# A query projection as a job of its own, with new orders for the engines of an attention block

### What does this kernel compute?

```python
xn = _layernorm(x, axis=-1)                       # x is (2, 2048, 256)
q = (xn @ wq).reshape(Bx, Sx, 16, 16)
k = (xn @ wk).reshape(Bx, Sx, 4, 16)
v = (xn @ wv).reshape(Bx, Sx, 4, 16)
q = _apply_rope(q, cos, sin)
k = _apply_rope(k, cos, sin)
...
scores = jnp.einsum('bshd,bthd->bhst', q, k) * scale
scores = jnp.where(causal[None, None, :, :], scores, jnp.float32(-jnp.inf))
attn = jax.nn.softmax(scores, axis=-1)
out = jnp.einsum('bhst,bthd->bshd', attn, v).reshape(Bx, Sx, Dx) @ wo
...
y = jnp.real(jnp.fft.ifft(jnp.einsum('bnd,do->bno', jnp.fft.fft(xn, axis=-1), w), axis=-1))
return x + out + y + bias
```

### Which lines change?

The job "k" now makes the key projection alone and takes the bank; a new job "q" makes the query projection into the same bank, later in PE's queue, and signals ScalarE and VectorE. The wait for the query weights moves to "q". The string PLAN and the string BANKS are new as a whole, so that the jobs of all engines stand in another order and use other banks. The one-element exponential on ScalarE (T) and its tile are removed. Each kind of job computes what it did; the number of halves of "b" done as pairs ("B") goes from 26 pairs to 19. In each direction the string of digits is cut here to its first line.

```diff
@@ -51,16 +51,16 @@
 
 
     PLAN = (
-        "SNXSttkuNvXRLtStkmmuRmNOmvXaHLFaaSttmmmmaaNakaRsdaaXbbubasbHbattaLabakaRbbBppMmmsabbHubabaBmmabababb"
-        "ppabLbdevsbabbbapbbapppbabbeepabbambabbpaabbbpppabbamvepaabbbppaamsmpabbbappbabbappBabbppaBabpbbabpa"
-        "BpppaBbappaabeesbbabpabBapeebbbbappbTabBbbppBaaeBBesebbBapppabbbapppabbbappbbbabbpabbbappabbbapbbbap"
-        "paBbappbbapbaBBppppseeBBbbppppeBbbbbeBBbbpppbbBBepppeBbbpppBbbpppBBbbpppppppeeee"
+        "NStNtkuXvSqXtONtkqRLmSmmmuHRXavLttaaFakNXmmmmSqaaaLsdHbRbaadabbasmtaBatmaabbkaBqaaRmmspbbbbapppaHbbu"
+        "aabbbpppbaBsepBbbaabbpppaabbbpppabbaLbbppbbaabvemabbBmesaabbppppabbbapbbammeababppbbabaBpbbabbbbppaB"
+        "ppabbpbbaaesMeaabbpuaabbpbbpaBappBabppbaBbapppbbaabbppababbpseevbbbbaeppaBabpppbaabeebabbbpbabbabpba"
+        "bpbabbppbbabbapbbabbbbpppeesBbbBpppppeBbbBpppbbbbbbbbeebbBbbppppBbbbbpppppeBbbBpppppppeeee"
     )
     BANKS = (
-        "0123456013425601345620123401562340156234501602316045162301456234015601345260123645016201356412034560"
...
+        "0120001201345012325634012563401345601025634156023410256013420563412012563456123124356012345623401456"
...
     )
     EPS = 1e-5
     LOWEST = -3.0e38
@@ -121,7 +121,8 @@
             ends += [("out", b)] if ends_block(n) else []
         jobs = {
             "t": [("t", c, d) for c in range(NC) for d in range(KC)],
-            "k": [("qk", c) for c in range(NC)],
+            "k": [("k", c) for c in range(NC)],
+            "q": [("qk", c) for c in range(NC)],
             "u": [("vT", c) for c in range(NC)],
             "v": [("v", c) for c in range(NC)],
             "m": [(k, c, p) for c in range(NC) for p in range(PAIRS) for k in ("ks", "qs")],
@@ -138,7 +139,6 @@
             "H": [("high", c) for c in HI_ACT],
             "L": [("low", c) for c in range(NC)],
             "O": [("tables",)],
-            "T": [("table",)],
             "F": [("fold",)],
             "M": [("residual",)],
         }
@@ -160,11 +160,13 @@
                 job = ("both", job[1])
             kind = job[0]
             done_s = len(set(s_at.values()))
-            if letter in "tkuvmabBpsed":
+            if letter in "tkquvmabBpsed":
                 pe.append(job)
             if kind == "mix":
                 take(("out", LAST), 1)
-            elif letter in "tkuvmbsed" and job != ("out", LAST):
+            elif kind == "k":
+                take(("qk", job[1]), 1)
+            elif letter in "tuvmbsed" and job != ("out", LAST):
                 take(job, 1)
             elif letter in "aB":
                 take(job, PAIRS)
@@ -179,7 +181,7 @@
                 dve.append(job)
             if letter in "SR" or letter == "X" and job[1] < LATE:
                 dve.append(job)
-            if letter in "TH":
+            if letter == "H":
                 act.append(job)
             if letter == "L":
                 (pool if job[1] in LO_POOL else dve).append(job)
@@ -258,7 +260,6 @@
         var = sb("var", [P, NC * CT], fp32)
         power = sb("power", [P, NC * CT], fp32)
         rstd = sb("rstd", [P, NC * CT], fp32)
-        scrap = sb("scrap", [P, 1], fp32)
         pmax = sb("pmax", [P, STEPS, 2, CT, 8], fp32)
         smax = sb("smax", [P, 2, 2 * CT], fp32)
         spart = sb("spart", [P, 2, 4 * CT], f32r)
@@ -595,12 +596,8 @@
                     high_parts(job[1])
                 elif job[0] == "d1":
                     copy_first(job)
-                elif job[0] == "d2":
+                else:
                     copy_mix(job)
-                else:
-
-                    act.wait_ge(S["rstd_ready"], 1)
-                    nc.scalar.activation(scrap[:, :], rstd[:, 0:1], ACT.Exp)
 
         @block.vector
         def _(dve):
@@ -747,12 +744,11 @@
                     last = nc.tensor.transpose(bank[:, i * P:(i + 1) * P], x_tile(c * CT + i)[:, d * P:(d + 1) * P], ident[:, :])
                 last.then_inc(S["s_full"], 1)
 
-            def project_kq(job):
+            def project_keys(job):
 
                 c = job[1]
                 pe.wait_ge(S["wk_in"], 16)
-                pe.wait_ge(S["wq_in"], 16)
-                bank = free_bank(job)
+                bank = free_bank(("qk", c))
                 w = CH // 2
                 for d in range(KC):
                     pe.wait_ge(S["s_free"], S_AT["t", c, d] + 1)
@@ -761,6 +757,13 @@
                             to = m * HALF + a * GW
                             mm(bank[to:to + GW, 0:w], wk_sb[:, d, m * GW:(m + 1) * GW], xnT[:, d, c * CH + a * w:c * CH + (a + 1) * w],
                                start=(d == 0), stop=(d == KC - 1), tile_position=(0, to))
+
+            def project_queries(job):
+
+                c = job[1]
+                pe.wait_ge(S["wq_in"], 16)
+                bank = bank_at(job)
+                w = CH // 2
                 for p in range(PAIRS):
                     for d in range(KC):
                         own = xnT[:, d, c * CH:(c + 1) * CH].rearrange("k (t s) -> k t s", t=CT)[:, :, 0:QT]
@@ -952,8 +955,10 @@
             for job in PE_ORDER:
                 if job[0] == "t":
                     to_xnT(job)
+                elif job[0] == "k":
+                    project_keys(job)
                 elif job[0] == "qk":
-                    project_kq(job)
+                    project_queries(job)
                 elif job[0] == "vT":
                     project_v(job)
                 elif job[0] == "v":
```

More of the change, by code:

```diff
@@ L53, in attention_fourier_block @@
     PLAN = (
-        "SNXSttkuNvXRLtStkmmuRmNOmvXaHLFaaSttmmmmaaNakaRsdaaXbbubasbHbattaLabakaRbbBppMmmsabbHubabaBmmabababb"
-        "ppabLbdevsbabbbapbbapppbabbeepabbambabbpaabbbpppabbamvepaabbbppaamsmpabbbappbabbappBabbppaBabpbbabpa"
-        "BpppaBbappaabeesbbabpabBapeebbbbappbTabBbbppBaaeBBesebbBapppabbbapppabbbappbbbabbpabbbappabbbapbbbap"
-        "paBbappbbapbaBBppppseeBBbbppppeBbbbbeBBbbpppbbBBepppeBbbpppBbbpppBBbbpppppppeeee"
+        "NStNtkuXvSqXtONtkqRLmSmmmuHRXavLttaaFakNXmmmmSqaaaLsdHbRbaadabbasmtaBatmaabbkaBqaaRmmspbbbbapppaHbbu"
+        "aabbbpppbaBsepBbbaabbpppaabbbpppabbaLbbppbbaabvemabbBmesaabbppppabbbapbbammeababppbbabaBpbbabbbbppaB"
+        "ppabbpbbaaesMeaabbpuaabbpbbpaBappBabppbaBbapppbbaabbppababbpseevbbbbaeppaBabpppbaabeebabbbpbabbabpba"
+        "bpbabbppbbabbapbbabbbbpppeesBbbBpppppeBbbBpppbbbbbbbbeebbBbbppppBbbbbpppppeBbbBpppppppeeee"
     )
     BANKS = (
-        "0123456013425601345620123401562340156234501602316045162301456234015601345260123645016201356412034560"
-        "3601245360123645023164501235642013456234015640123405634012560123456234012563401235640123456034012563"
-        "4123405612340560123450162345601236450123456034561205634012563401562013456201342560134562340123564015"
-        "6234015623401562340156234015623401562340156234012563401325640123456012"
+        "0120001201345012325634012563401345601025634156023410256013420563412012563456123124356012345623401456"
+        "0123012456013256342015601234010563421051206345601234655601234015620134256010342560120341562340156234"
+        "0125634012563040123456401562356014256340120356124056301243562453012645230162560134230145623456012534"
+        "6201562345601234560123012563401256012304561230412356401235645016234011"
     )
```

### What did one profiled run look like?

How to read it: one execution, slowest core, us unless ns; L and a number is a source line. 1 busy time by engine, 2 the same in 40 slices (tenths; PEclk the granted TensorE clock), 3 DMA queues, 4 the chain that set the end, 5 groups by cost and what they waited for, 6 DMA issues and landing times.

```text
span 149.0 us, 4912 instructions; the slowest of 8 cores (147.4 to 149.0 us)
## 1 busy us (share of the span) xinstructions
PE 141.1 (95%) x2052; PEld 99.1 (66%) x2052; DVE 110.2 (74%) x167; ACT 101.3 (68%) x203; POOL 63.7 (43%) x116
## 2 busy tenths in 40 slices
PE   5997998999999999999999999999999999999981
PEld 5953485776666676676676576666766777677750
DVE  2646979999989997999998999965999971120021
ACT  3025366732939877885786955997887898999900
POOL 7812150569996999447007500192047010470000
PEclk9999599999999999999999999999999999999999
DMA  4799999400000000000000001000100000010001
GB/s 138 172 255 295 292 276 319 117 4 2 2 5 2 4 4 2 4 0 4 0 7 0 4 0 36 5 7 0 37 4 0 4 4 2 4 37 4 4 0 35
DMA packets 7077, 7.81 MB, mean 52 GB/s; under 512 B 1040, under 2 KB 5776, under 8 KB 7056
## 3 DMA queue, kind: packets, MB, share of 16 engines
q1 hardware_dynamic: 7056, 7.51, 17.8%
HBM read 6.92 MB, written 0.52 MB: 50 GB/s over the span
## 4 chain that ended last, share of the span: by engine, by line
PE 81%; DVE 6%; DMA 5%; issue 2%; ACT 2%; SPq 2%; POOL 1%; DVEq 0%; POOLq 0%
PE psO L885 23%; PE ps L837 15%; PE ps L853 12%; PE ps L868 5%; DMA x_sb<-x_keys 5%; PE ps L939 3%; PE ps L762 3%; PE ps L930 3%; PE ps L747 2%; PE ps L767 2%; PE ps L900 2%; PE ps L840 1%; PE ps L808 1%; PE ps L919 1%; PE ps L909 1%
## 5 line engine op out<-in xcount | busy, mean ns | idle before, releaser
L663 DVE TENSOR_REDUCE pmax<-ps 128x2 f32<-128x1024 f32 (+1 forms) x64 | 71.0, 1154 | 4.0 <-PE ps L837 2.1
L837 PE MATMUL ps<-k_st,q_st 64*128 64x512 f32 (+3 forms) x160 | 34.9, 428 | 0.7 <-ACT q_st L516 0.6
L853 PE MATMUL ps<-q_st,k_st 64*128 64x512 f32 (+3 forms) x108 | 26.6, 398 | 0.0
L532 ACT ACTIVATE prob<-ps 128x512 f32<-128x512 f32 (+3 forms) x44 | 21.4, 535 | 5.4 <-PE ps L853 4.9
L837 PEld LDWEIGHTS ps<-k_st,q_st 64*128 64x128 f32 x160 | 16.3, 186 | 8.1 <-issue 3.1
L532 ACT ACTIVATE x_sb<-ps 128x512 f32<-128x512 f32 (+3 forms) x36 | 17.4, 548 | 2.3 <-PE ps L853 2.1
L885 PE MATMUL psO<-prob,v_sb 128*17 128x128 f32 (+3 forms) x576 | 18.4, 265 | 0.0
L853 PEld LDWEIGHTS ps<-q_st,k_st 64*128 64x128 f32 x108 | 14.3, 185 | 4.5 <-issue 1.4
L885 PEld LDWEIGHTS psO<-prob,v_sb 128*17 128x17 f32 x576 | 13.2, 97 | 5.7 <-issue 3.4
L448 POOL TENSOR_SCALAR x_sb<-x_sb 128x256 f32<-128x256 f32 x12 | 4.8, 402 | 25.4 <-ACT x_sb L532 19.9
L540 ACT ACTIVATE prob<-ps 128x1024 f32<-128x1024 f32 x14 | 14.2, 1036 | 1.9 <-PE ps L868 1.9
(11 more groups left out here) (94 smaller groups left out, 249.4 us busy)
## 6 DMA issues: line engine op xcount, KB each, us to landing
x_sb<-x_keys SPq DMA_DIRECT2D x3, 512.0 KB, 8.0
turns<-rope SPq DMA_DIRECT2D x4, 256.0 KB, 6.2
turns<-rope SPq DMA_DIRECT2D x8, 128.0 KB, 6.8
w<-w_freq SPq DMA_DIRECT2D x1, 516.0 KB, 7.9
x_sb<-x_keys SPq DMA_DIRECT2D x2, 256.0 KB, 3.0
dft_sb<-dft SPq DMA_DIRECT2D x1, 512.0 KB, 8.1
xo<-x_own SPq DMA_DIRECT2D x1, 512.0 KB, 9.8
out_rows<-xo SPq DMA_DIRECT2D x4, 128.0 KB, 1.7
```

Of the source, the lines that this page charges most:

```text
L532: nc.scalar.activation(prob_slot(g)[:, h, 0:w], bank[:, 0:w], ACT.Exp).then_inc(S["s_free"], 1)
L663: nc.vector.reduce_max(flat[:, :, at], two[:, :, 0:w], AX.X).then_inc(S["a_free"], 1)
L837: last = mm(two[:, h, at:at + w], q_st[half(h), p, b * CT + t, :, :].rearrange("j r q -> j (r q)"), k_st[half(h), p, first:first + w], sta ...
L853: mm(bank[:, 0:R * w], k_st[half(h), p, t * P:(t + 1) * P], q_st[half(h), p, b * CT + s0 // QT:(b + 1) * CT, :, :].rearrange("j t r q -> j ...
```

### How fast was the old version?

| what | before |
|---|---|
| time of three runs, us | 151.66 (151.54 to 151.75) |
| span of the profiled execution (core 0), us | 149.0 |
| spans of all cores, us | 147.4 to 149.0 |
| TensorE (PE) busy | 141.1 us, 95% |
| VectorE (DVE) busy | 110.2 us, 74% |
| ScalarE (ACT) busy | 101.3 us, 68% |
| GpSimd (POOL) busy | 63.7 us, 43% |
| busy from 60 to 80 us: PE, DVE, ACT | 19.89, 19.45, 15.06 of 20 us |
| busy from 80 to 100 us: PE, DVE, ACT | 20.00, 17.87, 15.13 of 20 us |
| busy from 120 to 130 us: PE, DVE, ACT | 10.00, 2.86, 8.98 of 10 us |
| busy from 130 to 140 us: PE, DVE, ACT | 10.00, 1.03, 9.91 of 10 us |
| TensorE's granted clock from 16 to 20 us | 0.63 of full speed |
| share of PE in the chain that ended last | 81% |
| share of DVE in that chain | 6% |

### What was expected?

TensorE was taken to bound the kernel, with VectorE close behind. Of 1.3 us saved (0.1 at the start, 0.6 odd runs, 0.6 changes of kind) about half gets through: 0.7 us less, 150.9 us, range 149.4 to 152.3 us.

### Faster or slower?

The kernel now needs 0.58% more time.

The changed kernel takes 152.41 us (median of 20 runs; the kernel before 151.69 us, also of 20). The ratio is 1.0058, with a 95% interval of 1.0038 to 1.0079: about 0.9 us slower. (Three of the 20 runs, of 153.76, 154.31 and 164.57 us, are in a slower, disturbed state, and the ratio leaves such runs out.)

The account below looks back on a forecast made before the run.

Parts of the forecast that it names:

- The start stays as it is: At the start: the second chunk's transposes still wait for its normalised rows, so little moves; 0.1 us counted.
- the query projection behind the values only moves idle time: At the start: work ahead of the second chunk's rows fits in the time before them whatever its order.
- the 0.1 us that I counted for a copy out of ScalarE's way: Before the first scores: spreading jobs ahead of the value projection move a 0.4 us ScalarE copy; VectorE limits the gain.
- TensorE saves 1.3 us in the middle: Dense middle stretch: TensorE's savings, of which nearly full VectorE lets through about half, 0.7 us less.
- fewer odd runs of half tiles: Middle, TensorE: runs of "b" with an odd number of halves, 0.08 us each, go from 30 to 22: 0.6 us less.
- The 0.6 us for changes of kind: Middle, TensorE: changes between score, value and other jobs go from 114 to 109, a value run costing 0.12 us extra.
- The stretch behind the last row maximum stays: The tail: both orders have 42 halves of "b" and 27 "p" left, so its length does not change.
- The way to a slower time: Dense stretch: new banks make TensorE wait for VectorE's reductions or ScalarE's exponentials, giving 152.5 us; slower overall had chance 0.24.
- some fifteen waits: Dense stretch, the slower case: TensorE's waits for VectorE or ScalarE through the new banks, 0.1 us each.

### Why was the prediction wrong?

It said 150.9 us, faster, in a range up to 152.3 us; the time is 152.41 us, and 0.6% slower than before. The cause of the loss is the new order of jobs with its deal of banks, in two parts that were shown by crossing the strings of the two kernels at the last job of row maxima. Times here count on each core from the landing of the second chunk of x, and the core that takes least is compared. With only the part up to the last row maxima new, the time to the end went from 137.65 to 138.28 us. With only the part behind it new it went to 137.97 us, and with both to 138.56 us. The split of the query projection from the key projection, with the old order kept, measured 137.63 us: it neither gives nor takes.

- **The start stays as it is, and the query projection behind the values only moves idle time.** "The start" is the time up to the first reduction of scores, "ahead" the order up to the last job of row maxima. Right on the cores compared: the first reduction of scores began 13.0 us behind the landing in both kernels, and the 0.1 us that I counted for a copy out of ScalarE's way did not show. It failed on cores where the second chunk lands soon after the first is worked off. With the values ahead of the queries, ScalarE's copies of the first chunk's keys and queries begin 4.6 us after its copy of the transposed x, before 2.9 us, and VectorE's rotation has to wait for them. A core with the new order ahead and the chunk landed at 9.77 us:

```profile
15.69 0.69 DVE L633 TENSOR_TENSOR turn<-ps,turns 128x512 f32<-128x512 f32 x1 [1.27 <-ACT kq L489]
```

In the six kernels with the new order ahead 19 of the 41 cores with a granted clock of 1.00 from 12 to 24 us show this wait, of 0.16 to 1.27 us; of the 33 such cores with the old order ahead none does, nor with the split alone. Early cores are seldom the slowest, and what this part costs the timed run no run isolates.
- **TensorE saves 1.3 us in the middle, by fewer odd runs of half tiles and fewer changes of kind, and half of it gets through.** This step failed first in the sum. From the landing to the last row maximum VectorE is the engine that counts: busy 102.5 of 111.0 us before and 102.7 of 111.3 us after, with 8.5 and 8.6 us idle. In the five kernels with the old order ahead the last row maximum came at 110.97 to 111.02 us, in the six with the new one at 111.25 to 111.40 us: 0.3 us later, not 0.7 us earlier. TensorE was shown busy for 98% of this stretch before, and I took that for the limit, though the page of the profile says itself that the ends of matmuls are modelled. Whether the 1.3 us is really saved on TensorE no run shows. What the runs showed in its place is a trade among VectorE's waits: for scores they grew from 4.2 us in 13 waits to 6.0 us in 17, and those at the ends of steps, 1.8 us, vanished. The 0.3 us stand as 0.23 us more busy time for the same 142 instructions. They are not slower, the 64 wide reductions take 1.22 us each in both. In a row such reductions begin every 1.13 to 1.15 us, so that they overlap, and after a wait they do not: with two more waits in all, about 0.2 us is my estimate of what is lost so. The order and the deal of banks changed together here, and no run separates them. The 0.6 us for changes of kind also stood on thin ground: the same trace of before has runs of three value tiles of 1.11 and 1.12 us beside the one of 1.44 us that I took, and by those a change costs nothing.
- **The stretch behind the last row maximum stays, since both orders have 42 halves and 27 value tiles left behind the last row maximum.** This step failed too: the stretch grew from 26.64 to 27.27 us. Equal counts were not equal work for the engine that sets its length, which is ScalarE: 19.18 of the first 20 us. Where each exponential stands, and what backlog the engines bring to the start of the stretch, matter as well. Three things were seen in runs that change one part each. The order ahead leaves a backlog: with the old order behind it, the exponentials of the last step still began 0.29 us late (5.19 for 4.90 us). The order behind leaves ScalarE without work for 0.33 and 0.16 us: with the old order ahead of it, they began 0.27 us late. In the changed kernel both meet, and they begin at 5.45 us. Moving one value tile behind the first scores brought that to 5.01 us and gave back 0.23 us at the end. And pairs count: without its 13 pairs in this stretch the kernel before took 0.47 us longer. I had noted how many halves were left and not how many of them were pairs (13 before, 8 after). But five pairs more in the changed kernel's own order gave nothing: ScalarE then waited 0.41 us, where it had waited 0.10 us, for scores that TensorE began no earlier.
- **The way to a slower time was a deal of banks that makes TensorE wait in the dense stretch, 152.5 us.** The side was right and the time near, the cause not borne out. Dealing the banks behind the last row maximum anew was worth 0.05 us in the changed kernel. In the old order of jobs behind the new one, a deal of mine took 0.37 us more than nearly all of the old banks (27.25 and 26.88 us), so banks can cost this much. The deal ahead of the maximum was not tested by itself. The trace shows TensorE waiting there for VectorE 0.7 us in two waits, before 0.2 us in one, which is not some fifteen waits; but waits for scores grew on VectorE, and the deal may have a share in that.

### What carries over to other kernels?

Before counting a saving on the engine that the profile shows as busiest, ask which engine's idle time it would shorten. If another engine is busy 92% of a stretch and its idle time is bound up in the order, the saving may come to nothing. Compare its waits by what it waits for, since equal sums can hide a trade (here 1.8 us of waits at the ends of steps for 1.8 us of waits for scores). And look at more than the best core: a reordering at the start that was free on one core cost up to 1.3 us on another, whose input had landed earlier. A kernel of several coupled queues has to be read stretch by stretch: here VectorE sets the pace up to the last row maximum and ScalarE behind it. For the last stretch count what its pacing engine has to do in its own instructions, and look at what runs dry just before the last batch of its work: one value tile of 0.44 us ahead of the first scores cost 0.1 to 0.2 us at the end.

### What did the runs show of the hardware?

The start varies by more than a change of this size. The second chunk of x landed at 9.5 to 11.8 us in the profiled executions, and this spread is there with either order. And in nine of the eleven kernels one or two cores show a fall of TensorE's granted clock between 12 and 20 us. Core 5 of the changed kernel, whose clock fell, and core 4, whose clock did not (stretch, length, PE, PEld, DVE, ACT, POOL, clock, DMA share, GB/s):

```profile
12.00:16.00 4.00, 2.07 (x17) 1.52 (x13) 2.74 (x12) 1.95 (x4) 1.98 (x4) 1.00 1.03 272
16.00:20.00 4.00, 3.88 (x26) 2.04 (x27) 3.90 (x9) 1.19 (x2) 0.00 (x0) 0.58 1.02 267
```

```profile
12.00:16.00 4.00, 2.94 (x18) 2.08 (x18) 2.77 (x11) 2.04 (x4) 1.98 (x4) 1.00 1.07 282
16.00:20.00 4.00, 3.69 (x37) 2.91 (x38) 3.83 (x13) 2.11 (x5) 0.00 (x0) 1.00 1.06 259
```

A mean of 0.58 over 4 us means that most of it ran at the lower of the two levels, 1.2 GHz. In the 4 us before, TensorE had been busy for 2.07 us on core 5 and for 2.94 us on core 4. This does not tell such cores apart: on core 0 of the kernel before, whose clock fell too, it was 2.88 us, and on its core 1, whose clock did not, 2.99 us. From the landing to the end core 5 took 139.4 us, 0.8 us more than core 4. That core 0 (0.63 from 16 to 20 us) took 138.4 us, 0.8 us more than its core 1. The time is that of the slowest core, and late landings (a spread of 1.0 us over the cores of that one execution) and such falls are of the size by which single runs of the kernel before differ, 150.53 to 153.08 us; no run shows their shares. Measured from the last row maximum, one execution resolves about 0.1 us. From the landing to that maximum it does not: there the cores of one kernel with a granted clock of 1.00 from 12 to 24 us differ by 0.1 to 1.4 us.
